# A message-passing kernel on one core: the first weighted sum on TensorE as loops of four rounds, with the blocks of the last pair in four parts under branches

## The diff under test

In the first sum a pair with units and blocks is, on TensorE, a loop of four rounds. A round holds four units. Behind the first of them stand four branches, each on the loop's counter, and one of them is taken: the quarter of the last pair's blocks (13, 12, 12 and 12), with the spot products behind the second quarter. The slot rows and the turn of the weights (a transpose for a later pair) follow the loop. VectorE adds the spots' results after the fourth step of one-hots and not after the third. The second sum is as before on TensorE, its code only moved into functions.

```diff
+BODY = 4
+QUARTERS = [(0, 13), (13, 25), (25, 37), (37, NB)]
...
-            def products_of_unit(n, i, h, k):
+            def products_of_unit(n, i, h, k, more=None):
...
-                early = k if isinstance(i, int) and n + i + h == 0 else 2
+                early = k if n + i + h == 0 else 2
+                if more is not None:
+                    u = more * BODY + u
+                    hot = more * (BODY // 2) + hot
...
+                    if more is not None:
+                        pe.sem_inc(pe_ok, 1)
...
+            def spots(n, i, h):
+
+                D = i * 2 + (n * NDB + h)
+                pe.wait_ge(slots_copied, D - 1)
+                pe.wait_ge(spot_ready, D - 1)
+                for b in range(2):
+                    there = pb[7][:, (2 + b) * P:(3 + b) * P]
+                    mm = nc.tensor.matmul(there[0:F, :], slots2[:, h, b, :], spot[:, h, b, :], start=True, stop=True)
+                mm.then_inc(spotted, 1)
+
+            def before_blocks(n, i, h):
+
+                D = i * 2 + (n * NDB + h)
+                if n == 0 and 2 <= D + 1 < NDB:
+                    pe.wait_ge(pair_step, 5 * (D + 1) + 1)
+                pe.wait_ge(wgt_made, i * (4 * GU) + (n * NDB * 2 * GU + h * 2 * GU))
+                if n or 2 * i + h > 1:
+                    pe.wait_ge(rowt_ready, D - 1)
+
+            def blocks_of_pair(h, lo, hi):
+
+                for a in range(lo, hi):
+                    half = F * (a % 2)
+                    mm = nc.tensor.matmul(pb[6][half:half + F, 0:2 * P], X[:, a, :], A[:, 1 - h, a, :], start=(a < 2), stop=(a >= NB - 2))
+                if hi == NB:
+                    mm.then_inc(mixed, 1)
...
+            def looped_pair(n, i, h, unit=True, mix=True, put=True):
+
+                def quarter(at):
+
+                    if mix:
+                        if at == 0:
+                            before_blocks(n, i, h)
+                        blocks_of_pair(h, *QUARTERS[at])
+                    if put and at == 1:
+                        spots(n, i, h)
+
+                if not unit:
+                    for at in range(len(QUARTERS)):
+                        quarter(at)
+                elif not mix:
+                    for k in range(2 * GU):
+                        products_of_unit(n, i, h, k)
+                else:
+                    with pe.Fori(0, 2 * GU // BODY) as more:
+                        products_of_unit(n, i, h, 0, more)
+                        for at in range(len(QUARTERS)):
+                            with pe.If(more == at):
+                                quarter(at)
+                        for k in range(1, BODY):
+                            products_of_unit(n, i, h, k, more)
+                if mix:
+                    rows_of_slots(n, i, h, put)
+                if n == 0 and 2 * i + h + 2 < NDB:
+                    turn_weights(2 * i + h + 2)
+
             def pair(n, i, h, unit=True, mix=True, put=True):
 
-                D = i * 2 + (n * NDB + h)
+                if n == 0:
+                    looped_pair(n, i, h, unit, mix, put)
+                    return
...
-                    if put and t == 2:
+                    if put and t == (3 if n == 0 else 2):
                         dve.wait_ge(spotted, D - 1)
```

More of the change, by code:

```diff
@@ new lines, in blocks_of_pair, with rows_of_slots @@
+            def blocks_of_pair(h, lo, hi):
[4 more added lines that the diff above has]
+                    mm.then_inc(mixed, 1)
+            def rows_of_slots(n, i, h, put):
+                D = i * 2 + (n * NDB + h)
+                pe.wait_ge(rowt_ready, D)
+                if put:
+                    pe.wait_ge(summed, D - 1)
+                for b in range(2):
+                    mm = nc.tensor.matmul(pb[7][:, b * F:(b + 1) * F], rowT[:, 1 - h, b * P:(b + 1) * P], fold[:, :], start=True, stop=True)
+                mm.then_inc(slot_rows, 1)
@@ L1108, in pair @@
                     if put and k == 2:
[L1109 to L1114, removed]
+                        spots(n, i, h)
                     if mix and k < MIXED:
                         if k == 0:
[L1117 to L1121, removed]
+                            before_blocks(n, i, h)
                         done = (k + 1) // EVERY * PART
-                        for a in range(done - PART, min(done, NB)) if (k + 1) % EVERY == 0 else range(done, NB) if k == MIXED - 1 else ():
-                            half = F * (a % 2)
-                            mm = nc.tensor.matmul(pb[6][half:half + F, 0:2 * P], X[:, a, :], A[:, 1 - h, a, :], start=(a < 2), stop=(a >= NB - 2))
                         if k == MIXED - 1:
-                            mm.then_inc(mixed, 1)
+                            blocks_of_pair(h, done - PART if (k + 1) % EVERY == 0 else done, NB)
+                        elif (k + 1) % EVERY == 0:
+                            blocks_of_pair(h, done - PART, done)
                     if mix and k == MIXED + 1:
[L1129 to L1136, removed]
+                        rows_of_slots(n, i, h, put)
             def turn_weights(d):
```

## The computation

```python
e = el[src] + er[dst] + rel_w[etype]
e_max = segment_max(e, dst, num_segments=n)
e_exp = exp(e - e_max[dst])
denom = segment_sum(e_exp, dst, num_segments=n)
a = e_exp / denom[dst]
out = segment_sum(a[:, None] * nfeat[src], dst, num_segments=n)
```

```python
messages = x[src] * edge_weights[:, None]
out = segment_sum(messages, tgt, num_segments=x.shape[0])
```

## The kernel as it stood

| what | value |
|---|---|
| time, median of 3 runs | 4678.85 us (4675.9 to 4680.14) |
| the profiled execution | 4674.62 us, its span 4672.8 us |
| TensorE (PE) busy, whole span | 3844.1 us, 82%, 103291 matmuls |
| VectorE (DVE) busy, whole span | 3632.2 us, 78% |
| ScalarE (ACT) busy, whole span | 1940.5 us, 42% |
| 2200 to 2400 us, in the first sum: PE, DVE, ACT busy | 194.95, 180.82, 133.76 us |
| the same stretch: granted TensorE clock | 1.00 |
| instruction fetches (DMA queue 8), whole span | 622 packets, 10.19 MB |

### One profiled run, no edit

How to read it: one execution, slowest core, us unless ns; L and a number is a source line. 1 busy time by engine, 2 the same in 40 slices (tenths; PEclk the granted TensorE clock), 3 DMA queues, 4 the chain that set the end, 5 groups by cost and what they waited for, 6 DMA issues and landing times.

```text
span 4672.8 us, 227772 instructions
## 1 busy us (share of the span) xinstructions
PE 3844.1 (82%) x103291; PEld 3135.7 (67%) x103291; DVE 3632.2 (78%) x4577; ACT 1940.5 (42%) x2437; POOL 947.1 (20%) x810
## 2 busy tenths in 40 slices
PE   5631875949629589999999997998998799999996
PEld 4631774948628567777777776997997566666665
DVE  5974785786875899899889885555555899999996
ACT  5300102001010066666666664664664454554543
POOL 0565757744144061001000000000000000000000
PEclk8975785967858799999999998998998799999998
DMA  6843352633414311111111113553552000000000
GB/s 152 262 142 49 82 161 73 185 109 88 140 21 148 112 55 59 58 59 58 60 59 57 62 55 113 177 178 127 179 179 103 8 11 10 11 10 10 11 10 18
DMA packets 240238, 404.47 MB, mean 87 GB/s; under 512 B 110258, under 2 KB 167860, under 8 KB 239524
## 3 DMA queue, kind: packets, MB, share of 16 engines
q1 hardware_dynamic: 213928, 383.16, 26.1%
q0 software_dynamic: 25472, 10.79, 1.1%
q10 hardware_dynamic: 184, 0.08, 0.0%
HBM read 287.89 MB, written 110.03 MB: 85 GB/s over the span
## 4 chain that ended last, share of the span: by engine, by line
PE 69%; DVE 14%; issue 6%; POOL 4%; ACT 2%; DMA 1%; DVEq 0%; SPq 0%; ACTq 0%
PE psum L1125 19%; PE psum L1098 16%; PE psum L1165 13%; PE psum L928 11%; PE psum L1086 3%; DVE space L1655 2%; POOL heads_d L618 2%; POOL gath L626 2%; PE psum L896 1%; PE psum L870 1%; PE psum L1174 1%; PE psum L884 1%; DVE space L1435 1%; DVE V L1420 1%; PE psum L1009 1%
## 5 line engine op out<-in xcount | busy, mean ns | idle before, releaser
L782 ACT COPY space<-psum 128x784 f32<-128x784 f32 x1184 | 965.5, 815 | 670.5 <-PE psum L1098 668.7
L1098 PEld LDWEIGHTS psum<-space 64*128 64x128 bf16 x56832 | 828.3, 94 | 312.5 <-issue 156.3
L1098 PE MATMUL psum<-space 64*128 64x49 bf16 x56832 | 960.4, 184 | 87.0 <-DVE space L1655 43.6
L1125 PE MATMUL psum<-space,X 128*64 128x256 f32 x7252 | 1022.7, 393 | 2.7 <-ACT space L782 1.8
L1655 DVE TENSOR_TENSOR space<-space 128x2352 bf16<-128x2352 bf16 x592 | 814.2, 1375 | 0.0
L928 PE MATMUL psum<-table,space 128*128 128x56 bf16 x24300 | 682.3, 189 | 118.5 <-DVE space L1305 76.0
L928 PEld LDWEIGHTS psum<-table,space 128*128 128x128 fp8e4 x24300 | 667.6, 97 | 133.1 <-issue 117.5
L1647 DVE TENSOR_TENSOR space<-space,V 128x2048 bf16<-128x2048 bf16 x592 | 720.7, 1217 | 0.0
L1165 PE MATMUL psum<-space 128*128 128x192 bf16 x7252 | 628.8, 247 | 11.8 <-ACT space L815 11.8
L1302 DVE TENSOR_REDUCE space<-psum 128x1512 f32 (+1 forms) x300 | 519.0, 1732 | 144.5 <-PE psum L928 140.6
L1165 PEld LDWEIGHTS psum<-space 128*128 128x128 bf16 x7252 | 595.3, 98 | 37.6 <-issue 36.9
(11 more groups left out here) (286 smaller groups left out, 2890.9 us busy)
## 6 DMA issues: line engine op xcount, KB each, us to landing
space<-adj_d SPq DMA_DIRECT2D x148, 784.0 KB, 4.2
space<-onehots SPq DMA_DIRECT2D x240, 432.0 KB
adj_d<-space SPq DMA_DIRECT2D x222, 192.0 KB
onehots<-space SPq DMA_DIRECT2D x60, 432.0 KB, 3.4
space<-digit_rows SPq DMA_DIRECT2D x60, 378.0 KB
adj_d<-space SPq DMA_DIRECT2D x74, 208.0 KB
space<-cw_d SPq DMA_DIRECT2D x37, 160.0 KB, 2.2
cw_d<-space SPq DMA_DIRECT2D x4, 1184.0 KB, 13.2
```

What stands on the lines that cost most here:

```text
L782: nc.scalar.copy(A[:, h, :, b * P:(b + 1) * P].rearrange("p a (w s) -> p w a s", w=2)[:, :, :, c:c + UC], psum[:, 2 + 2 * (k % 2):4 + 2 * ...
L1098: mm = nc.tensor.matmul(psum[:, 2 + 2 * (k % 2) + w, c * NB:(c + 1) * NB], ohlo[lo:hi, ring, col // 2, :, col % 2], ohw[lo:hi, ring, r, co ...
L1125: mm = nc.tensor.matmul(pb[6][half:half + F, 0:2 * P], X[:, a, :], A[:, 1 - h, a, :], start=(a < 2), stop=(a >= NB - 2))
```

## Forecast, written ahead of the run

TensorE was taken to bound the first sum. A pair was to take 33.8 us plus 1.2 for branches, 35.0 us, 3.4 more than before; over 36 pairs +122 us, giving about 4800 us, between 4755 and 4890.

## Measured

Slower: a run takes 3.3% more time than it did.

The changed kernel takes 4828.16 us (median of 9 runs, 4812.47 to 4849.13). The kernel before, run beside it, has a median of 4674.41 us. The ratio is 1.0326, with a 95% interval of 1.0306 to 1.0345: about 154 us slower. The profiled execution took 4839.8 us, its span 4837.9 us.

A forecast was written before the change was run, and what follows sets the result against it.

The forecast's parts named there:

- TensorE bounds the first sum: First sum: TensorE has almost no idle time, waiting for VectorE's last one-hot product only 9.8 us in 700 us.
- waits 0.9 us for the refill in three of four rounds: First sum: TensorE has 2.4 us of work during VectorE's 3.33 us refill, so it waits about 0.9 us.
- the slot rows fill the gap in the last: Last round of a pair, first sum: slot rows occupy TensorE during VectorE's refill, so no wait there.
- The 0.1 us for semaphores: Round of the first sum on TensorE: 0.1 us for semaphores within a cycle of 8.3 us.
- A pair takes 33.8 us without branches: First sum: four rounds of 8.3 us make 33.3 us, with the spot products 33.8, against 31.6 before.
- the lump, taken as 12.25 blocks at the 0.25 us: Behind each round's first unit: 12.25 blocks at 0.25 us take 3.1 us, as four blocks take 1.01.
- Branches add 1.2 us a pair: TensorE's loop, first sum: 0.7 us if once a pair, 2.8 if once a round; 1.2 us taken.
- The shorter code returns nothing: First sum: the shorter code saves no time, since TensorE hardly waits for issue there.
- The way to the other side: First sum: VectorE's lead hides refills, branches are free, the 0.45 us wait goes: 16 us less, 4663 us; faster 0.04.

## Looking back

### Why the kernel became slower, and where the prediction was off

The change made the kernel 154 us slower (4674.4 to 4828.2 us), nearly all of it in the first sum, where a pair of bands went from 31.7 to 36.4 us on average in the profiled executions. There are two causes, and they don't simply add.

**The main cause is the place of the blocks together with the branches: behind the first unit of a round the blocks no longer cover VectorE's refill, and what TensorE is idle there and at the branches brings its clock down.** A lump is a quarter of the last pair's blocks, 12 or 13 in one row. VectorE has two buffers of one-hots for two units each and refills one in 3.33 us, once its second unit is multiplied. The changed kernel gives TensorE only two units and a third one's first products to do meanwhile, so TensorE waits up to 0.9 us three times a pair. The order alone, unrolled and without a branch, made the kernel 52 us slower (4732.0 us). With loop and branches kept and the lump moved behind the second unit (the spot products then go ahead of it), where it lies over the refill, the wait for VectorE fell from 43.2 to 0.2 us in 700 us and the kernel took 4712.0 us: 116 us of the 154 came back by this move. In unrolled code the same move was worth 39 us (4732.0 against 4693.1 us).

**The loop with its branches costs 80 to 100 us where the blocks stand behind the first unit, and 19 us where they stand behind the second** (4712.0 us against 4693.1 us unrolled). Some 10 us of the first figure are the loop's: with the blocks in the loop but under no branch the kernel took 4736.7 us, or about 4745 with the block that it does too few of. In the profiled execution the changed kernel spends 3.1 us a pair more than the unrolled one with the same order, and it has two main parts:

- The clock, 1.6 us a pair. The waits of 0.8 us and the gaps at branches come close together ahead of a lump; 36 of 108 lumps of twelve blocks then took up to 4.5 us and not 2.8, at a granted clock of 0.51 to 0.54. The blocks kept TensorE busy for 1000.8 us and not 943.1, 57.7 us more for the same work. Take away the branches on the blocks, and the lumps stay fast (unrolled 1 of 108 slow; loop with no branch on the blocks 3 of 144). Take away the wait for VectorE and keep the branches, and none of 74 is slow; the clock fell there seven times and not 33, over smaller products, 24 us in all at the lower level, so at most 12 us lost (an estimate, half of 24).
- Issue gaps, 1.2 us a pair: 1.7 against 0.5 in the unrolled kernel. They are 0.23 us before the third quarter and 0.49 before the last, and further ones of up to 2 us early in a pair. With the blocks in the loop but under no branch the issue gaps were 0.3 us a pair.

That the branches seem cheap (19 us) behind the second unit has a second reason besides the clock: there the unrolled kernel has as many issue gaps as the one with branches, 1.65 us a pair each.

The prediction, point by point:

- *TensorE bounds the first sum and waits 0.9 us for the refill in three of four rounds; the slot rows fill the gap in the last.* Right in mechanism and in size: the unrolled kernel with this order waits 0.91 us three times in each undisturbed pair, and 0.41 us in the fourth round, where nothing was forecast. The 0.1 us for semaphores in the round's sum had no row; in that kernel VectorE starts 0.04 us after TensorE's last product of the second unit, and TensorE some 0.05 us after the refill, so the term holds.
- *A pair takes 33.8 us without branches, 2.2 more than before.* Too much. Such a pair took 32.9 us undisturbed and 33.2 us on average, 1.5 more. The term that was mis-sized is the lump, taken as 12.25 blocks at the 0.25 us that a block takes in groups of four. In a row of twelve it takes 0.23 (from the start of such a row to the next product 2.75 us pass). The order was forecast at 36 x 2.2 = 79 us; it measured 52.
- *Branches add 1.2 us a pair, between 0.7 and 2.8.* Too little, and this is the step that missed. The changed kernel took 96 us more than the unrolled one with its order (4828.2 against 4732.0 us), 2.7 us a pair and more than twice the term, at the very end of its bracket; in the profiled execution, which ran slower than the median, 36.4 less 33.2 is 3.1 us a pair. The allowance had been read from one issue gap behind a loop's end, which holds neither the gaps of skipped quarters nor the clock. That the new waits could lower TensorE's clock was not thought of, though it is half of the 3.1 us (1.6).
- *The shorter code returns nothing.* Right: instruction fetches fell from 10.19 to 7.11 MB, and the issue gaps grew from 0.2 to 1.7 us a pair.
- *The way to the other side, that VectorE stays far enough ahead.* It can't: its next refill hangs on TensorE's second unit, not on its own idle tenth. It waited for that unit 113.3 us in 700, where it had waited 64.3.
- The total, 4800 us with 4755 to 4890, held the measured 4828 us, and in part by luck, since one term was 27 us too large and the other some 50 us too small.

The Trainium skill, Advanced Engine Details and Errata, Control Flow Timing, gives about 108 ns for a compare-and-branch. The trace shows more per skipped part: the gap ahead of a lump grows from 0.23 to 0.49 us with one more quarter skipped, about 0.25 us each, in which the arithmetic on the loop's counter is counted too. Worked out from that figure, an estimate, twelve skips of 0.108 us are 1.3 us a pair or 47 us in all; the issue gaps measured 1.2 us a pair more than in the unrolled kernel with the same order, 42 us in all, though not all of them stand at a branch, and the clock came on top.

What stays open: what makes the issue gaps of up to 2 us early in a pair. They went with the branches on the blocks, but no run here separates the jump itself from the supply of instructions behind it. That the idle time ahead of a lump is what lowers the clock is read from where the falls stand, not from a run that changed the idle time alone.

### What to carry to other kernels

When work is regrouped on an engine that is nearly saturated, count for each buffer what the engine still has to do between freeing it and needing it again, and put the lump there: one unit later was worth 116 us under the branches, and 39 us in unrolled code, with the same products. Price new waits on TensorE twice, once as idle time and once as matmuls at half clock behind them; many small gaps close together did it here although none was longer than 2 us. A loop by itself was nearly free; branches that skip code on the busy engine were not, above all next to a wait.

### What the runs showed of the hardware beyond that

- TensorE's clock fell for a single lump and rose again before its end: the granted clock was 1.00 with 1.10 of 2.10 us busy, then 0.54 over the next 3.7 us, and 1.00 again behind it. The page's 40 slices hide this, as each slice that lies inside the first sum shows a 9, before and after the change. The slow lump counts as busy time, so it shows in the blocks' mean record (407 ns against 388 in unrolled code of the same order) and not as a wait.
- The lower clock slows small products too, although their records hardly show it: 48 of the 64x49 matmuls took 1.18 us at it and 0.80 at the upper level, while the mean of one record went from 183 to 215 ns. The f32 blocks' records went from 383 ns on average to a median of 631 in a slow lump.
- f32 blocks run faster in long rows: twelve in 2.75 us, against three times 1.01 us in groups of four between units.
- Unrolled code with the lump behind the second unit had 1.65 us of issue gaps a pair, with no branch in it, where the kernel before had 0.2 us; its pairs without such gaps took 29.9 us. Whether TensorE comes up against the supply of instructions there is not shown. A loop with no skipped code and the lump over the refill wasn't tried.
